# Cross attention in two layers: middle batches without loops, masked scores written to SBUF, VectorE's copies moved

## The edit

VectorE writes the masked scores into the PR ring in SBUF and ScalarE takes the exponential in place there; a score now waits for the mask step (shifted) of three heads earlier, not for its exponential (prob). The copies that VectorE makes of layer 0's pairs stand ahead of both mask steps of a pair, where they stood between them. The steps of values1, out1 and one part of the value products are dealt out otherwise. The loops over batches 1 to 14 are written out on all five engines.

```diff
@@ -180,12 +180,12 @@
         K1_AHEAD = K1_EARLY[23][1]
         K1_LATE = spans({0: 4})
         K1_STEPS = {p: (i + K1_AHEAD, j + K1_AHEAD) for p, (i, j) in K1_LATE.items()}
-        V1_STEPS = spans({1: 2, 2: 4, 3: 2, 5: 2, 6: 2, 10: 5, 11: 4, 12: 3, 13: 4, 14: 4, 15: 4})
+        V1_STEPS = spans({1: 3, 2: 3, 4: 2, 5: 2, 8: 2, 10: 4, 11: 4, 12: 2, 13: 5, 14: 5, 15: 4})
         FIRST_K1_STEPS = spans({2: 7, 3: 7, 4: 7, 5: 7, 6: 7, 7: 7, 8: 6})
         FIRST_V1_STEPS = spans({9: 6, 10: 6, 11: 6, 12: 6, 13: 6, 14: 4, 15: 2})
-        OUT1_STEPS = {7: (0, 3), 8: (3, 8)}
+        OUT1_STEPS = {6: (0, 4), 7: (4, 8)}
         PV0_PARTS = {9: (0, 0, 3), 12: (1, 0, 3)}
-        PV1_TAIL = {4: (5, 0, 6)}
+        PV1_TAIL = {3: (5, 0, 6)}
 
         K1_BANK = (0, 1, 0, 1)
         REP_BANK = (SCO[:, 2, 0:C * T], SCO[:, 0, 0:C * T], TP[:, 1, 0:C * T], TP[:, 0, 0:C * T])
@@ -334,7 +334,7 @@
                 store_keys1(b + 1, 1)
 
             batch(0, True)
-            with sp.Fori(1, NB - 1) as b:
+            for b in range(1, NB - 1):
                 batch(b, False)
 
             sp.wait_ge(scored, NH * (NB - 1) - 8)
@@ -586,7 +586,7 @@
                             pe.wait_ge(q0_zero, 2)
                     for k in (2 * p, 2 * p + 1):
                         if k >= 3 or not first:
-                            pe.wait_ge(prob, NH * b + k - 2)
+                            pe.wait_ge(shifted, NH * b + k - 2)
                         score(b, k)
                     if p in PV1_TAIL and not first:
                         h, i, j = PV1_TAIL[p]
@@ -614,7 +614,7 @@
                         pe.wait_ge(vb_ev, 1)
                         pe.wait_ge(rs_ev, 1)
                     if p in OUT1_STEPS and not first:
-                        if p == 7:
+                        if p == 6:
                             pe.wait_ge(attn, 3 * b)
                         out1(b - 1, range(*OUT1_STEPS[p]))
                     if p >= 2:
@@ -643,7 +643,7 @@
                 out_half(b, 3, range(3))
                 sums_transposed(b, 1)
                 if more:
-                    pe.wait_ge(prob, NH * b + 32)
+                    pe.wait_ge(shifted, NH * b + 32)
                     pe.wait_ge(ct_l2, 2 * b + 4)
                     keys0(range(6))
                 else:
@@ -713,7 +713,7 @@
                     elif p == 20:
                         pe.wait_ge(k1ld[1], 64 * b + 64)
                     if p > 17:
-                        pe.wait_ge(prob, NH * b + 2 * p - 2)
+                        pe.wait_ge(shifted, NH * b + 2 * p - 2)
                     score(b, 2 * p)
                     if more and p in K1_EARLY:
                         for i in range(*K1_EARLY[p]):
@@ -727,7 +727,7 @@
                     elif not more:
                         repeated_keys(3)
                     if p > 16:
-                        pe.wait_ge(prob, NH * b + 2 * p - 1)
+                        pe.wait_ge(shifted, NH * b + 2 * p - 1)
                     if p == 16:
                         pe.wait_ge(rep_dve, 2 * b + 1)
                     elif p == 17:
@@ -750,7 +750,7 @@
                 out_half(b, 4, range(6))
 
             batch(0, True, True)
-            with pe.Fori(1, NB - 1) as b:
+            for b in range(1, NB - 1):
                 batch(b, False, True)
             batch(NB - 1, False, False)
             for p in (NPAIR - 2, NPAIR - 1):
@@ -814,9 +814,9 @@
 
                 dve.wait_ge(scored, NH * b + k + 1)
                 dve.sem_inc(met_dve, 1)
-                bank = SCO[0:T, k % 3, 0:S]
                 mask, scale = (MK0, -1.0) if k < 32 else (MK1, -SCALE1)
-                dve.tensor_tensor_reduce(out=bank, in0=bank, in1=mask[0:T, :], scale=scale, scalar=3.4e38,
+                dve.tensor_tensor_reduce(out=PR[0:T, k % NPR, 0:S], in0=SCO[0:T, k % 3, 0:S], in1=mask[0:T, :],
+                                         scale=scale, scalar=3.4e38,
                                          op0=ALU.add, op1=ALU.min, accum_out=MN[0:T, k:k + 1]).then_inc(shifted, 1)
 
             def probs_out(b, p):
@@ -906,19 +906,22 @@
                                              in1=WO1[:, c, :], op0=ALU.mult, op1=ALU.add)\
                         .then_inc(wv_c, 1)
 
+            dve.wait_ge(pool_zero, 3)
+
             def batch(b, first, more):
                 dve.wait_ge(l_mk0, 16 * b + 16)
                 for p in range(L0P):
-                    if p == 0 and not first:
-                        probs_out(b - 1, NPAIR - 3)
+                    if p % 4 == 0 and (p > 0 or not first):
+                        if p > 0:
+                            probs_out(b, p - 3)
+                        else:
+                            probs_out(b - 1, NPAIR - 3)
+                    elif p == 2 and not first:
+                        probs_out(b - 1, NPAIR - 1)
                     if first and p in (4, 6, 8, 10):
                         keys1_scaled(b, p // 2 - 2)
-                    shift(b, 2 * p)
-                    if p == 2 and not first:
-                        probs_out(b - 1, NPAIR - 1)
-                    elif p in (4, 8, 12):
-                        probs_out(b, p - 3)
-                    shift(b, 2 * p + 1)
+                    for k in (2 * p, 2 * p + 1):
+                        shift(b, k)
                     if not first and p == 0:
                         keys1_scaled(b, 2)
                     elif not first and p == 3:
@@ -931,9 +934,9 @@
                         repeat_sums(b - 1, 2)
                     if p == 5 and not first:
                         unit_outputs(b - 1, 2)
-                    if p == 9 and not first:
+                    if p == 8 and not first:
                         result(b - 1)
-                    if p == 10:
+                    if p == 9:
                         repeat_sums(b, 0)
                     if p == 13:
                         unit_outputs(b, 0)
@@ -1004,7 +1007,7 @@
                     shift(b, 2 * p + 1)
 
             batch(0, True, True)
-            with dve.Fori(1, NB - 1) as b:
+            for b in range(1, NB - 1):
                 batch(b, False, True)
             batch(NB - 1, False, False)
             probs_out(NB - 1, NPAIR - 3)
@@ -1043,8 +1046,7 @@
 
             def exps(b, k):
                 act.wait_ge(shifted, NH * b + k + 1)
-                wait_from(act, pt_mm, NPAIR * b + k // 2 - 2)
-                act.activation(PR[0:T, k % NPR, 0:S], SCO[0:T, k % 3, 0:S], ACT.Exp, bias=MN[0:T, k:k + 1],
+                act.activation(PR[0:T, k % NPR, 0:S], PR[0:T, k % NPR, 0:S], ACT.Exp, bias=MN[0:T, k:k + 1],
                                scale=-1.0, accum_out=SM[0:T, k:k + 1]).then_inc(prob, 1)
 
             def probs_out(b, p):
@@ -1188,7 +1190,7 @@
                         act.activation(GB[:, :], OA[:, :], ACT.Copy, scale=GT[:, 0:1]).then_inc(gb_ev, 1)
 
             batch(0, True, True)
-            with act.Fori(1, NB - 1) as b:
+            for b in range(1, NB - 1):
                 batch(b, False, True)
             batch(NB - 1, False, False)
             exps(NB - 1, NH - 2)
@@ -1259,7 +1261,7 @@
                 pool.tensor_tensor(Y[0:T, :], Y[0:T, :], GB[0:T, :], ALU.add).then_inc(y_b, 1)
 
             batch(0, True)
-            with pool.Fori(1, NB - 1) as b:
+            for b in range(1, NB - 1):
                 batch(b, True)
             batch(NB - 1, False)
```

## The computation

```python
# layer 0, per batch
q, k, v = x @ Wq + bq, ctx @ Wk + bk, ctx @ Wv + bv          # 32 heads, 8 kv heads, 16 columns each
attn = softmax(q @ k.T / sqrt(16) + mask0)                    # 100 x 361 per head
x = attn @ v @ Wo + bo + x
x = (x - mean(x)) * rsqrt(var(x) + 1e-6) * gamma + beta
# layer 1, per batch
a = layer_norm(ctx)
Q, K, V = x @ Wq.T, a @ Wk.T, a @ Wv.T                        # 16 heads of 32 columns
out = softmax(where(mask1, Q @ K.T * 32 ** -0.5, -inf)) @ V @ Wo.T
return x + tanh(gate) * out
```

## The kernel as it stood

| | |
|---|---|
| Median of 3 runs | 1224.02 us (1223.75 to 1224.24) |
| The profiled execution | 1225.07 us, span 1223.3 us |
| TensorE matmuls busy | 1150.0 us (94%) |
| VectorE, ScalarE, GpSimd busy | 801.3 us (66%), 766.9 us (63%), 251.5 us (21%) |
| Mask and extreme (L819, VectorE) | 768 of 548 ns |
| Exponential (L1047, ScalarE) | 768 of 567 ns, and 206 ns each to read the sum |
| Copy of a pair | 673 ns on ScalarE (L1058), 781 ns on VectorE (L829) |
| Instruction queues | 29 packets, 0.37 MB |

### One profiled run, no edit

The page is one execution under the profiler, slowest core; times in us unless marked ns, Lnnn a source line. Parts: engine busy times, 40 slices in busy tenths (PEclk is TensorE's granted clock), DMA queues, the critical chain, the costliest instruction groups (busy, mean ns, idle before and its releaser), DMA issues.

```text
span 1223.3 us, 32246 instructions
## 1 busy us (share of the span) xinstructions
PE 1150.0 (94%) x10003; PEld 944.6 (77%) x10003; DVE 801.3 (66%) x2370; ACT 766.9 (63%) x2179; POOL 251.5 (21%) x264
## 2 busy tenths in 40 slices
PE   4899999999999999999999999999999999999997
PEld 4678787787878778787887878788787878878786
DVE  4455676757576676757667675766767576675735
ACT  3374756757485674748568474866847476584744
POOL 1041212111131211113121121312122131211210
PEclk9799999999999999999999999999999999999999
DMA  7664536547363653726366472635647263564500
GB/s 235 178 178 103 147 86 154 131 101 185 74 161 87 140 144 89 196 70 165 89 132 152 89 184 72 167 95 123 158 92 178 71 159 100 125 166 94 136 14 8
DMA packets 77965, 153.77 MB, mean 126 GB/s; under 512 B 10528, under 2 KB 47200, under 8 KB 77296
## 3 DMA queue, kind: packets, MB, share of 16 engines
q1 hardware_dynamic: 77936, 153.40, 51.7%
HBM read 113.72 MB, written 39.65 MB: 125 GB/s over the span
## 4 chain that ended last, share of the span: by engine, by line
PE 74%; ACT 10%; issue 8%; DVE 5%; DMA 1%; ACTq 1%; DVEq 1%; POOL 1%; SPq 0%; POOLq 0%
PE TP L416 16%; PE PJ L365 15%; PE OA L436 6%; PE SCO L402 6%; PE SCO L682 5%; PE SCO L460 5%; PE PJ L468 5%; PE PJ L378 4%; ACT PT L1058 4%; ACT PR L1047 4%; PE SCO L365 2%; DVE SCO L819 2%; PE SCO L406 2%; PE OA L441 2%; DVE PT L829 1%
## 5 line engine op out<-in xcount | busy, mean ns | idle before, releaser
L819 DVE CUSTOM_DVE_ANT_0 SCO<-SCO,MK 100x361 f32<-100x361 f32 x768 | 405.0, 548 | 173.6 <-PE SCO L402 146.7
L1047 ACT ACTIVATE PR<-SCO,MN 100x361 f32<-100x361 f32 x768 | 427.7, 567 | 140.7 <-DVE MN L819 135.9
L416 PEld LDWEIGHTS TP<-ident,PR 100*128 100x128 f32 x2304 | 223.6, 141 | 103.1 <-ACT PT L1058 57.1
L416 PE MATMUL TP<-ident,PR 100*128 100x100 f32 x2304 | 270.4, 253 | 23.6 <-ACT PT L1058 11.8
L1058 ACT ACTIVATE PT<-TP 121x600 f32<-121x600 f32 x256 | 172.3, 673 | 48.6 <-PE TP L416 48.5
L402 PE MATMUL SCO<-K0S,Q0S 128*100 128x362 f32 x512 | 155.8, 370 | 18.9 <-ACT PR L1047 13.8
L1047 ACT ACTIVATION_READ_ACCUMULATOR PR<-SCO,MN 100x1 f32 x768 | 158.3, 206 | 0.0
L829 DVE COPY PT<-TP 121x600 f32<-121x600 f32 x128 | 99.9, 781 | 20.6 <-PE TP L416 19.3
L1216 POOL TENSOR_TENSOR K1F<-K1F,KB 128x364 f32<-128x364 f32 x64 | 50.7, 793 | 287.7 <-DVE K1F L811 287.7
L819 DVE DVE_READ_ACCUMULATOR2_ANT MN<- 100x1 f32 x768 | 109.5, 143 | 0.0
L402 PEld LDWEIGHTS SCO<-K0S,Q0S 128*100 128x100 f32 x512 | 73.0, 167 | 36.8 <-ACT PR L1047 27.0
(11 more groups left out here) (140 smaller groups left out, 1816.8 us busy)
## 6 DMA issues: line engine op xcount, KB each, us to landing
K1S<-k_scr SPq DMA_DIRECT2D x128, 364.0 KB, 6.4
k_scr<-K1HL SPq DMA_DIRECT2D x64, 364.0 KB, 2.7
Q0S<-q_scr SPq DMA_DIRECT2D x128, 100.0 KB, 4.1
K0S<-k_scr SPq DMA_DIRECT2D x64, 182.0 KB, 5.1
AT<-ctx_cols SPq DMA_DIRECT2D x16, 722.0 KB, 9.2
V<-ctx_rows SPq DMA_DIRECT2D x16, 484.0 KB
q_scr<-QHL SPq DMA_DIRECT2D x16, 400.0 KB, 2.5
k_scr<-K1HL SPq DMA_DIRECT2D x32, 182.0 KB, 3.0
```

The source lines that it names most:

```text
L416: last = pe.transpose(TP[:, k % 2, c * T:(c + 1) * T], PR[0:T, k % NPR, c * SP:c * SP + P], ident[0:T, 0:T])
L819: dve.tensor_tensor_reduce(out=bank, in0=bank, in1=mask[0:T, :], scale=scale, scalar=3.4e38, op0=ALU.add, op1=ALU.min, accum_out=MN[0:T, k ...
L1047: act.activation(PR[0:T, k % NPR, 0:S], SCO[0:T, k % 3, 0:S], ACT.Exp, bias=MN[0:T, k:k + 1], scale=-1.0, accum_out=SM[0:T, k:k + 1]).then ...
```

## Measured

Run time went down by 1.7%.

The changed kernel took 1204.26 us (median of 4 runs, 1202.63 to 1205.35) where the kernel before took 1224.13 us (1223.75 to 1225.72). The medians differ by 19.9 us. The ratio, taken over the runs, is 0.9826, with a 95% interval of 0.9813 to 0.9839, which is 21.3 us less. The profiled execution has a span of 1203.0 us.

A forecast was written before the change was run, and what follows sets the result against it. TensorE was taken to set the pace, with at most 2.7 us a batch to win. Terms of 0.7, 0.35 and 0.26 us made 1.3 us a batch, about 20 us over 15 batches: 1204 us, range 1185 to 1222 us.

The forecast's parts named there:

- TensorE's idle time, 2.7 us a batch: One middle batch: the most that could be won, 1.85 us of it over the first pairs, apart from small gaps.
- The release of the scores: Layer 0's first pairs: scores no longer wait for an exponential; about half of 1.5 us waited, so 0.7 us a batch.
- The copies: First pairs: VectorE's copies start one mask step earlier, scores ahead of time feed ScalarE sooner; 0.35 us a batch.
- The tables of steps: Order of TensorE's work within a batch: only moves work, so given nothing.
- The seam: Between a batch's last products and the next first scores: 0.26 us of issue goes with the loop.
- The way to a slower kernel: ScalarE-paced stretches: slower SBUF exponentials or late code fetch, 0.03 us for some 20 heads a batch, about 1234 us; chance 0.16.

## Afterwards

### Why the time fell, and where the prediction was right and wrong

**The main cause.** Of the 19.9 us between the medians (1224.13 to 1204.26 us; 21.3 us by the ratio), 2.7 us came from the written-out loops alone (ratio 0.9978). The other 17 to 19 us came from three parts that pay mostly together, in the stretch of layer 0's pairs (34.59 us a batch with the loops alone, 33.33 us with all): scores that wait for the mask step instead of the exponential, VectorE's copies ahead of both mask steps, and TensorE's independent products in other places. Beside the written-out loops, the early release alone added nothing (1222.25 against 1222.35 us). The release and the copies without the new tables gave 1216.01 us, the copies and the tables without the release 1219.00 us, and the release and the tables without the new place of the copies 1224.64 us, which is slower than the loops alone. Counted by ratios to the kernel before timed beside each, taking out the ring with its release gave back 14 us (taking out only the release 15 us, 1218.37 us), taking out the order of the copies 20 us, and taking out the tables 11.5 us. These three add to 46 us where by the same ratios 19 had been won, so no sum of separate terms can describe it. The copies alone and the tables alone were not tried.

Why they need each other can be read from one middle batch. From the first scores to the start of the seventh group of transposes the kernel before took 13.82 us (434.41 - 420.59), the kernel with written-out loops and the release alone 13.91 us (434.13 - 420.22), the kernel after 13.84 us (429.33 - 415.49). ScalarE's chain of two exponentials a pair, three copies in four and two conversions of keys is as long as before. But TensorE has done more by then: four steps of the last batch's output product. In the chain of waits of the kernel after:

```profile
426.54 0.70 PE TP L416 x6
427.24 0.33 PE SCO L402 x2
427.57 1.92 PE PJ L468 x8
429.49 0.52 PE TP L416 x6
```

In the kernel with written-out loops and the release alone, the seventh group of transposes (at 434.13 us) still stands ahead of all of that product:

```profile
433.44 0.56 ACT PT L1059
434.00 0.14 issue
434.13 0.71 PE TP L416 x6
434.84 0.33 PE SCO L402 x2
435.17 0.86 PE PJ L468 x4
```

Four steps, 1.92 us, were put in ahead and two steps of the values' projection (two of about 0.24 us) were put off to a later pair: some 1.4 us more work in the same time, which is about the 1.26 us by which the stretch is shorter than with the loops alone (34.59 to 33.33 us). This work needs nothing of the softmax. It pays there only if nothing holds TensorE's queue ahead of it and if the transposes behind it get their banks in time: the early release gives the first (with the wait for the exponential back, the second score of a pair stood 0.23 to 0.37 us idle in front of it), the order of the copies the second, the tables the work itself.

The order of the copies matters because the transposes of a pair write the banks that the copy of the pair before reads. With the tables new and the copies put back between the mask steps, the third group of transposes starts 5.58 us after the batch's first scores (425.18 - 419.60), against 4.82 us in the kernel after (420.24 - 415.42), and the ninth 19.71 us against 18.13. Over the span, 48 groups of transposes in layer 0's pairs stood idle behind one of VectorE's copies, 34.1 us in sum, each starting 0.15 us after the copy's end; with the copies ahead it is 16 groups and 2.8 us. With the old tables, beside the loops and the release, the copies between the mask steps cost only 18 groups and 8.0 us: there more independent work stood ahead of those transposes, five steps of the output product ahead of the ninth group, and it covered the wait. The new tables took this work away, so they need the earlier copies, and without them the stretch is 34.70 us, longer than with old tables and old copies (34.53 us). How much each of the moved steps is worth was not separated.

**The total: right, its terms not.** 1204 us was forecast, 1204.26 us measured, and the direction rested mainly on idle time around the first of layer 0's pairs; 1.12 of the 1.50 us a batch did come out of the stretch of those pairs. The agreement to a quarter of a microsecond is luck, since the release, the copies and the tables were all sized wrong. The forecast also took TensorE's idle time, 2.7 us a batch, as all that could be won. The busy time is no such floor: it fell from 1150.0 to 1137.0 us with the same 10003 matmuls, and the idle time only from 73.3 to 66.0 us. Adding the release to the written-out loops took 11.1 us off the busy time (1146.5 to 1135.4) and nothing off the span.

**The release of the scores: the term failed as a separate term.** The prediction gave it 0.7 us a batch, half of the wait of the score weights. Beside the written-out loops alone it brought nothing: the 18.8 us for which TensorE's scores had waited for exponentials went, and its idle time ahead of transposes grew from 30.6 to 58.4 us, 46.0 of it put down to ScalarE's copies. The step that failed is the reading of a wait as time to be won, when the next item in the queue waits for the same chain. In company the release was worth 15 us, 1.0 us a batch.

**The copies: right in kind, mis-sized.** The prediction saw that VectorE's copies start one mask step earlier, and they do end 0.8 us earlier (1.53 against 2.34 us after the transposes that they copy start). It gave this 0.35 us a batch, out of the transposes' wait for ScalarE's copies. What it missed is the transposes' wait for VectorE's own copies, which is where the earlier copies count once the new tables have taken away the work that covered it. Putting the copies ahead was worth 20 us with the rest in place, 1.4 us a batch.

**The tables of steps: wrong.** "The tables of steps only move work within the batch; I give them nothing", it said. With the release and the copies in place they were worth 11.5 us, 0.8 us a batch. Work moved out of a full stretch (TensorE was busy 44.05 of 44.30 us there) into one with idle time is work taken off the path.

**The seam: right, then partly given back.** The prediction gave it 0.26 us a batch. The seam did lose 0.26 us in the batch that was read, but with the loops alone layer 0's pairs became 0.21 us longer, and the whole was 2.7 us, about 0.19 us for each of 14 batches. The Trainium skill, page "Runtime: NRT & Kernel Launch", section "Instruction fetch mechanics", says that prefetch of instructions is sequential and that a taken branch out of the fetched window needs a fetch before execution goes on. This trace shows a pause at the seam (0.26 us of issue before, none after) but no such fetch: the instruction queues moved 0.37 MB with the loops and 1.79 MB with 16 batches written out, which fits three bodies of code against sixteen, so by these bytes the loops' code was not brought in again in each iteration. What the pause consists of stays open.

**The way to a slower kernel: real, but small.** The prediction feared 0.03 us more for each exponential that reads SBUF. It is 25 ns more (567 to 592), but the read of the sum behind it is 16 ns less, so 9 ns are left, and the time fell all the same. The Trainium skill, page "Advanced Engine Details and Errata", section "The Read-Write Bubble", says that ScalarE is closer to PSUM and VectorE closer to SBUF; this trace agrees on both: ScalarE's reading of SBUF is 25 ns longer, VectorE's writing of SBUF 17 ns shorter. Of the fear that written-out code is fetched late, at most a pause of 0.35 us in every fourth batch came true.

### What to carry to other kernels

Where several engines pass pairs round in a ring, a wait on the busiest engine is not time to be won until one has asked what the next item in its queue waits for: relaxing one wait here took 18.8 us of waiting off the scores, put more than that ahead of the transposes, and won nothing. What paid was to free the queue in front of independent work and then to put that work into the hole, out of a stretch that was already full. And work that is moved away may have covered another wait: once it was gone, a copy that frees banks for the busiest engine had to run as soon as its input was there. Behind one mask step it ended 0.8 us later, and TensorE stood idle for 34.1 us in sum.

### What the runs showed of the hardware

VectorE's read of the accumulator behind the mask step takes 82 to 84 ns when the step writes SBUF (five kernels) and 141 to 143 ns when it writes PSUM (three kernels), 768 in each. The difference of 60 ns is larger than that of the step itself, 17 ns.

Written-out loops raised the instruction queues' traffic from 29 packets and 0.37 MB to 138 packets and 1.79 MB, and the time fell all the same. They have one pause that the loops do not have: in batches 4, 8 and 12 of the kernel after, the stretch from the queries to layer 1 is 21.74 us where it is 21.39 us in the other middle batches (with the loops written out and nothing else changed, 21.53 us). VectorE's timeline shows it in batch 4, ahead of the step behind the two partial statistics:

```profile
390.70 0.43 DVE L970 BATCH_NORM_STATS2 YST<-R 100x6 f32<-100x256 f32 x1
391.62 0.21 DVE L973 BATCH_NORM_AGGREGATE YMV<-YST 100x2 f32<-100x12 f32 x1 [0.50 <-DVE YST L970]
```

and in batch 5 not:

```profile
461.36 0.43 DVE L970 BATCH_NORM_STATS2 YST<-R 100x6 f32<-100x256 f32 x1
461.93 0.21 DVE L973 BATCH_NORM_AGGREGATE YMV<-YST 100x2 f32<-100x12 f32 x1
```

The next operation starts 0.49 us after the last one's end in the one and 0.14 us in the other, at a fixed place every fourth batch. This may be the supply of instructions; no run tried it. It costs 3 times 0.35 us, 1 us of the 1204; in batch 0 the stretch is 21.74 us too, but it was 21.57 us already in the kernel before.
